# Down weights of a LoRA MLP: seven raw slots instead of three, loaded from the last pair's first slice on

## The chip, the cores and the metric

One core of one Trainium2 chip runs the whole program. The metric is the device time of one execution in microseconds. The kernel before takes 927.15 us (median of 3 runs, 926.75 to 929.46).

## What is computed

x has 128 x 32 rows of 512 columns, read as 32 tiles of 128 rows (four samples of 32 rows each). All is float32. Every sample picks its adapters by an index.

```python
def lora_add(base, inp, A, B):
    t = einsum('bri,bni->bnr', A[idx], inp)
    return base + einsum('bor,bnr->bno', B[idx], t) * 0.5
gate = lora_add(x @ W_gate.T, x, A_gate, B_gate)      # 512 -> 1376, rank 16
up   = lora_add(x @ W_up.T,   x, A_up,   B_up)
act  = silu(gate) * up
x = x + lora_add(act @ W_down.T, act, A_down, B_down) # 1376 -> 512
x = x + einsum('bct,bcd->bdt', x, weights[condition]) # a 32x32 mix of a sample's rows
```

## The kernel before

**Arithmetic.** Every float32 operand is split into a high and a low part: ScalarE copies it into a rounded tile (hi), VectorE subtracts that from the raw data (lo), and TensorE multiplies hi by hi, hi by lo and lo by hi. So each loaded weight or activation passes through a raw slot, then ScalarE, then VectorE.

**Two passes.** The first pass goes over 16 pairs of tiles (PAIRS) and computes act; the second goes over the 32 tiles and computes the down projection, its adapter and the mix. Between them act goes through DRAM (the tensor turned): put sends each transposed piece out, get brings a tile back.

**A pair of the first pass** has three slices of the 1376 columns, q = 0, 1, 2, with 384, 512 and 480 columns (for each of the two tiles i a gate and an up product). TensorE's pair_step (L1209) runs dense products and then the adapter products (adapt, L1205 and L1206) for q = 0 and 2. The middle slice q = 1 is done by middle (L1158) as seven block products over sums of operands. Its fourth product writes a bank that u3 (L904, VectorE) has to read before product(g2, a22, t4) may write it again, and u5 (L908) has to be over before the last product. VectorE's pair_step (L931) orders for the last pair: gated(p, 0), u2, u3, u5, then b(p, i, 2) for both tiles (the lo split of the slice-2 adapter rows, L807, whose count is b_split), then middle(p) (L910). ScalarE's pair_step (L636) has silu(p, 0), p1_out, b(p, i, 2), silu(p, 1, 0), silu_sum.

**The down weights** lie where the gate and up weights were: chunks 0 to 7 (FRONT) in the first columns of wgu_hi and wgu_lo, chunks 8 to 10 in wt_hi and wt_lo. The raw chunks w_down[k], 128 x 512, come through three slots, dn_slots (L120): two halves of s_raw and a part of raw. load_down_pieces (L353) issues them on SyncE, and waits for wd_done k - 2 before chunk k takes a slot again. Chunks 0 to 2 are issued ahead of get(t0) and of the last pair's puts, chunks 3 to 10 after the puts of slices 0 and 1 and after get(t0 + 1), which waits for the last middle product (mul_done ALL - 2).

**Between the passes** ScalarE and VectorE run down_weights(0, FC), a_down(t0), act_t(t0, 0..2), then silu and gated of the last slice, then the first tile_step, which prepares tile 1: act_t, b_down(t0), a_down(t0 + 1). TensorE's down(t0, 0) waits at L1260 for wd_done FC, that is for all eleven chunks. GpSimd issues the gathers in program order: load_a_down(0), load_a_down(1), load_b_down(0), which waits for wd_done FC as its target is s_raw, and then those of the later tiles. Every engine works in the order in which its program stands; a wait holds up all that stands behind it.

Of the kernel before, what the change touches and what calls it, by code (L numbers as in the profile page):

```python
# [11 lines left out]
P = 128  # L12
# [28 lines left out]
def build(nc, x_rows, x_cols, w_gu, w_down, agu_all, ad_all, b_all0, b_all1, b_all2, bd_all, w_mix, chosen,  # L41
# [32 lines left out]
    with ExitStack() as ctx:  # L74
# [3 lines left out]
        def sem(name):  # L78
# [32 lines left out]
        row = sb("row", [P, TILES, SAMPLES + 2], I32)  # L111

# [7 lines left out]
        dn_slots = [s_flat[:, 0:512], s_flat[:, 512:1024], raw[:, 3 * 512:4 * 512]]  # L120
        assert QUADS * TURNED <= 3 * 512
        a_dn_raw = [raw[:, 4 * 512 + SAMPLES * AD * n:4 * 512 + SAMPLES * AD * (n + 1)]
                    .rearrange("p (s n) -> p s n", s=SAMPLES) for n in range(2)]
        xr = [act_sb[:, n, :] for n in range(2)]
# [19 lines left out]

        def at_part(part, tile, b):
            return (at_flat[part][tile.parity][:, P * batches[b].start:P * batches[b].stop]
                    .rearrange("p (c n) -> p c n", n=P))
# [12 lines left out]
        wd_ld = [sem(f"wd_ld{n}") for n in range(3)]  # L160
# [180 lines left out]
        def _(sp):  # L341
# [11 lines left out]
            def load_down_pieces(first, end):  # L353
                for k in range(first, end):
                    n = chunk_rows[k]
                    if k >= 3:
                        sp.wait_ge(wd_done, k - 2)
                    sp.dma_start(dn_slots[k % 3][0:n, :], w_down[k, 0:n, :]).then_inc(wd_ld[k % 3], 16)
# [80 lines left out]
            load_down_pieces(0, 3)  # L439
# [3 lines left out]
            for q in range(2):  # L443
                for i in range(2):
                    put(last, q, i)
# [3 lines left out]
            load_down_pieces(3, FC)  # L449
# [35 lines left out]
        def _(pool):  # L485
# [16 lines left out]
            def load_a_down(t):  # L502
                if t == 0:

                    pool.wait_ge(b_split, ALL)
                if t >= 2:
                    pool.wait_ge(ad_done, t - 1)
                for s in range(SAMPLES):
                    gather(a_dn_raw[t % 2][:, s, :], ad_all, row[:, t, s:s + 1], ad_ld[t % 2])

            def load_b_down(t):
                if t == 0:

                    pool.wait_ge(wd_done, FC)
# [40 lines left out]
        def _(act):  # L555
# [8 lines left out]
            def down_weights(first, end):  # L564
                for k in range(first, end):
                    n = chunk_rows[k]
                    act.wait_ge(wd_ld[k % 3], 16 * (k // 3 + 1))
                    if k == 0:

                        act.wait_ge(up_mm, ALL - 3)  # L570
                    hi(wd(0, k)[0:n, SR:SR + H], dn_slots[k % 3][0:n, :]).then_inc(wd_hi_done, 1)
# [64 lines left out]
            def pair_step(p, more=True, second=False):  # L636
# [20 lines left out]
                else:  # L657
                    silu(p, 1, 0)
# [101 lines left out]
            down_weights(0, FC)  # L760
            a_down(t0, first=True)
            for n in range(NS):
                act_t(t0, n, first=True)
            for i in range(2):
                silu(last, 2, i)
# [12 lines left out]
        def _(dve):  # L778
# [8 lines left out]
            def down_weights(first, end):  # L787
                for k in range(first, end):
                    n = chunk_rows[k]
                    dve.wait_ge(wd_hi_done, k + 1)  # L790
                    lo(wd(1, k)[0:n, SR:SR + H], dn_slots[k % 3][0:n, :], wd(0, k)[0:n, SR:SR + H]).then_inc(wd_done, 1)
# [139 lines left out]
            def pair_step(p, more=True, second=False):  # L931
# [15 lines left out]
                if more:  # L947
                    operand_sums(p + 1, first=second)
                    if second:
                        xt(p + 1)  # L950
                if not second:
                    u3(p)
                    u5(p)
                    if more:
                        xt(p + 1)
                for i in range(2):
                    b(p, i, 2)
# [153 lines left out]
            down_weights(0, FC)  # L1111
            a_down(t0)
            for n in range(NS):
                act_t(t0, n)
            gated(last, 2)
# [15 lines left out]
        def _(pe):  # L1131
# [121 lines left out]
            def down(tile, b, part=slice(None), first=False):  # L1253
                pe.wait_ge(at_done, tile.times(NS, b + 1))
                if b == 0:
                    pe.wait_ge(ad_done, tile.times(1, 1))
                    if first:

                        pe.wait_ge(mul_done, ALL - 2)
                        pe.wait_ge(wd_done, FC)  # L1260
                    else:
                        pe.wait_ge(h_done, tile.times(1, -1))
                for k in batches[b][part]:
                    r = chunk_rows[k]
                    for t, (a, w) in enumerate(((0, 0), (0, 1), (1, 0))):
# [103 lines left out]
```

## Time and profile before

| | |
|---|---|
| median of 3 runs | 927.15 us |
| the profiled execution | 927.07 us |
| its span, first to last instruction | 925.0 us |
| TensorE matmul busy | 892.5 us (96%), 4968 matmuls |
| VectorE / ScalarE / GpSimd busy | 648.0 / 370.1 / 446.1 us |
| DMA | 156.21 MB, mean 169 GB/s |
| mean granted TensorE clock | 0.984 of full speed |

The first pass runs from the start to about 585 us, the second from about 597 to the end. Busy time is that in which an engine executes an instruction; for the matmuls, which are pipelined, the ends are modelled. The granted clock has two levels, 1.2 and 2.4 GHz, given as 0.5 and 1.0. A wait is put down to the instruction or transfer that released it last.

### The profile page before, as it was taken

What the parts mean: (1) busy time and instruction counts of PE and PEld (TensorE: products, weight loads), DVE (VectorE), ACT (ScalarE), POOL (GpSimd) and SP (SyncE); (2) the same over time, 40 slices, a digit from 0 to 9 for tenths busy, and PEclk for the clock granted to TensorE, in tenths of its full rate; (3) what the DMA queues carried; (4) which work ended last, traced back from release to release, by engine and by line L of the source; (5) the groups of instructions that cost most, each with busy time, mean ns of one, the idle gap of its engine ahead of it and who ended that gap; (6) DMA issues with size and microseconds to landing.
All of it is one profiled execution on the core that took longest, in us unless ns stands there. A gap on an engine that the chain in (4) does not pass through costs nothing.

```text
span 925.0 us, 15560 instructions
## 1 busy us (share of the span) xinstructions
PE 892.5 (96%) x4968; PEld 805.5 (87%) x4968; DVE 648.0 (70%) x1195; ACT 370.1 (40%) x691; POOL 446.1 (48%) x423
## 2 busy tenths in 40 slices
PE   8799899999999999999999999499999999999996
PEld 7687788888888888888888888499999999999996
DVE  5767878678678678678678677556666666666664
ACT  5535334334334334334334333433443443443441
POOL 4344345345346345345245244356666666666640
PEclk9899999999999999999999999799999999999998
DMA  8564654554654554654554555677677677677661
GB/s 298 172 202 128 205 160 125 177 153 122 185 155 117 178 155 125 185 157 117 173 167 117 181 161 152 182 189 197 187 198 186 187 195 188 187 195 188 187 171 46
DMA packets 112568, 156.21 MB, mean 169 GB/s; under 512 B 28608, under 2 KB 82496, under 8 KB 112544
## 3 DMA queue, kind: packets, MB, share of 16 engines
q1 hardware_dynamic: 88992, 81.98, 30.1%
q0 software_dynamic: 23552, 73.95, 29.0%
q8 instruction: 11, 0.18, 0.1%
q14 instruction: 13, 0.11, 0.1%
HBM read 124.42 MB, written 31.46 MB: 169 GB/s over the span
## 4 chain that ended last, share of the span: by engine, by line
PE 89%; DMA 3%; DVE 3%; POOL 2%; issue 2%; ACT 1%; SPq 0%; DVEq 0%; ACTq 0%; POOLq 0%
PE ps L1267 30%; PE ps L1144 11%; PE ps L1146 11%; PE ps L1145 11%; PE ps L1174 5%; PE ps L1176 5%; PE ps L1175 5%; PE ps L1205 4%; PE ps L1206 4%; POOL raw L487 2%; DMA s_raw<-in_w_down 1%; DMA raw<-in_b_all,row 1%; PE ps L1290 1%; PE ps L1278 1%; PE ps L1292 1%
## 5 line engine op out<-in xcount | busy, mean ns | idle before, releaser
L487 POOL DMA_INDIRECT raw<-in_b_all,row x96 | 107.1, 1115 | 259.7 <-DVE b_gu L807 245.4
L1144 PE MATMUL ps<-wgu_hi,xt_hi 128*128 128x480 f32 (+2 forms) x544 | 204.1, 375 | 5.4 <-DVE wgu_lo L780 5.4
L1146 PE MATMUL ps<-wgu_hi,xt_lo 128*128 128x480 f32 (+2 forms) x544 | 204.0, 375 | 0.0
L1145 PE MATMUL ps<-wgu_lo,xt_hi 128*128 128x480 f32 (+2 forms) x544 | 203.5, 374 | 0.0
L487 POOL DMA_INDIRECT raw<-in_agu_all,row x128 | 138.4, 1081 | 56.2 <-issue 53.5
L487 POOL DMA_INDIRECT raw<-in_ad_all,row x128 | 132.8, 1038 | 44.4 <-issue 39.8
L807 DVE SCALAR_TENSOR_TENSOR b_gu<-raw,of_lo,b_gu 128x1024 fp32r<-128x1024 f32 (+2 forms) x96 | 109.7, 1170 | 54.4 <-ACT b_gu L557 54.4
L557 ACT ACTIVATE b_gu<-raw 128x1024 fp32r<-128x1024 f32 (+2 forms) x96 | 91.1, 966 | 103.2 <-DMA raw<-in_b_all,row 103.0
L1144 PEld LDWEIGHTS ps<-wgu_hi,xt_hi 128*128 128x128 f32 x544 | 102.5, 188 | 21.2 <-issue 6.2
L1145 PEld LDWEIGHTS ps<-wgu_lo,xt_hi 128*128 128x128 f32 x544 | 102.5, 188 | 15.7
L1146 PEld LDWEIGHTS ps<-wgu_hi,xt_lo 128*128 128x128 f32 x544 | 102.4, 188 | 14.5
L557 ACT ACTIVATE tt_hi<-tt_raw 128x256 fp32r<-128x256 f32 (+1 forms) x64 | 23.3, 365 | 161.0 <-DVE tt_raw L829 91.4
L1205 PE MATMUL ps<-b_gu,tt_hi 128*128 128x512 f32 (+2 forms) x192 | 72.8, 379 | 6.4 <-DVE tt_lo L780 6.3
L487 POOL DMA_INDIRECT s_raw<-in_bd_all,row x32 | 36.8, 1149 | 77.4 <-DVE b_gu L807 62.4
L1206 PE MATMUL ps<-b_gu,tt_lo 128*128 128x512 f32 (+2 forms) x192 | 72.3, 377 | 0.0
L609 ACT ACTIVATE act_sb<-ps 128x384 f32<-128x384 f32 (+2 forms) x82 | 44.1, 545 | 68.9 <-PE ps L1206 68.9
L851 DVE STREAM_TRANSPOSE blocks<-act_sb 128x512 f32<-128x512 f32 (+1 forms) x96 | 63.9, 665 | 6.9 <-DMA turned<-blocks 2.4
L1267 PE MATMUL ps<-wgu_hi,wt_hi 128*128 128x320 f32 (+1 forms) x256 | 55.9, 300 | 11.6 <-DVE wt_lo L780 11.6
L1267 PE MATMUL ps<-wgu_lo,wt_hi 128*128 128x320 f32 (+1 forms) x256 | 56.0, 300 | 0.0
L1267 PE MATMUL ps<-wgu_hi,wt_lo 128*128 128x320 f32 (+1 forms) x256 | 55.5, 298 | 0.0
L1267 PE MATMUL ps<-wgu_hi,xt_lo 128*128 128x256 f32 (+1 forms) x256 | 54.5, 294 | 0.0
L1267 PE MATMUL ps<-wgu_hi,xt_hi 128*128 128x256 f32 (+1 forms) x256 | 54.4, 293 | 0.0
(129 smaller groups left out, 1833.6 us busy)
## 6 DMA issues: line engine op xcount, KB each, us to landing
turned<-blocks SPq DMA_DIRECT2D x64, 256.0 KB
raw<-turned SPq DMA_DIRECT2D x64, 176.0 KB, 4.1
sums<-turned SPq DMA_DIRECT2D x64, 176.0 KB, 4.3
raw<-in_x_cols SPq DMA_DIRECT2D x16, 512.0 KB, 4.9
act_sb<-in_x_rows SPq DMA_DIRECT2D x32, 256.0 KB
out<-act_sb SPq DMA_DIRECT2D x32, 256.0 KB, 2.6
turned<-blocks SPq DMA_DIRECT2D x32, 192.0 KB
sums<-in_w_gu SPq DMA_DIRECT2D x9, 256.0 KB, 4.7
```

The costliest lines, as they stand in the source:

```text
L487: return nc.gpsimd.indirect_dma_start(to, None, rows, bass.IndirectOffsetOnAxis(at, 0)).then_inc(sem, 16)
L557: return nc.scalar.activation(dst, src, ACT.Copy)
L807: return nc.vector.scalar_tensor_tensor(dst, src, of_lo[:, 0:1], dst.bitcast(F32), ALU.mult, ALU.subtract)
L851: nc.vector.transpose(blocks[:, i, :, 0:n, :].rearrange("p k c j -> p c k j"), act_sb[:, slot_of(q, i), 0:P * n].rearrange("p (c k j) -> p ...
L1144: nc.tensor.matmul(ps, x_hi, w_hi, start=(c == 0), stop=False)
L1145: nc.tensor.matmul(ps, x_hi, w_lo, start=False, stop=False)
L1146: last = nc.tensor.matmul(ps, x_lo, w_hi, start=False, stop=(with_a and c == HC - 1))
L1174: nc.tensor.matmul(ps, a_hi[c], b_hi[c], start=first and c == 0, stop=False, skip_group_check=not first)
L1175: nc.tensor.matmul(ps, a_hi[c], b_lo[c], start=False, stop=False, skip_group_check=not first)
L1205: nc.tensor.matmul(ps, tt_hi[:, i, g, :], rows, start=alone, stop=False, skip_group_check=done)
L1206: nc.tensor.matmul(ps, tt_lo[:, i, g, :], rows, start=False, stop=True, skip_group_check=done).then_inc(up_mm if g else gate_mm, 1)
L1267: last = nc.tensor.matmul(d_banks[tile.parity][half][:, 0:cols.stop - cols.start], at_part(a, tile, b)[0:r, k - batches[b].start, :], wd(w ...
```

## The change

The raw down weights get seven slots: the three of before, two in a new tile more_raw, and two in raw, at columns that hold the adapter rows b_raw of the first pass until the last b_split. The first of these two (slot 5) also lies over the raw slot of the A_down rows of odd tiles. The eleven chunks become twelve pieces: of chunks 0 to 7 the first 448 columns each (pieces 0 to 7; 448 is where the first slice's columns of wgu end), the last 64 columns of all eight in one piece (piece 8), then chunks 8 to 10 whole (pieces 9 to 11).

- SyncE issues pieces 0 to 4 where chunks 0 to 2 were. After the puts of the last pair's slice 0 it waits for the last b_split and issues pieces 5 to 11, five of them behind wd_done 1 to 5; then come the puts of slice 1 and get(t0 + 1).
- ScalarE splits pieces 0 to 4 inside the last pair, after b(p, i, 2) and ahead of silu(p, 1, 0), once slice 0's products are done; pieces 5 to 8 after the pair, then a_down(t0) and act_t(t0, 0..1), then pieces 9 to 11.
- VectorE does the same; in the last pair it has b(p, i, 2) ahead of u3 and u5 and pieces 0 to 4 behind them.
- GpSimd's load_a_down(1) now waits for all twelve pieces (wd_done DN).
- TensorE's first down waits for nine pieces, and ahead of chunks 8, 9 and 10 for the tenth, eleventh and twelfth.

```diff
@@ -109,6 +109,7 @@
         ident = sb("ident", [P, P])
         rows_of = sb("rows_of", [P, 3], I32)
         row = sb("row", [P, TILES, SAMPLES + 2], I32)
+        more_raw = sb("more_raw", [P, 2, 512])
         td_own, tdt_raw = t_own[:, 0], tt_raw[:, 0]
@@ -117,10 +118,13 @@
         h_hi, h_lo, b_dn = (later[:, H * n:H * (n + 1)] for n in range(3))
         s_flat = s_raw[:].rearrange("p o n -> p (o n)")
         at_raw = (raw[:, 0:QUADS * TURNED], sums[:].rearrange("p s n -> p (s n)")[:, 0:QUADS * TURNED])
-        dn_slots = [s_flat[:, 0:512], s_flat[:, 512:1024], raw[:, 3 * 512:4 * 512]]
+        dn_slots = [s_flat[:, 0:512], s_flat[:, 512:1024], raw[:, 3 * 512:4 * 512], more_raw[:, 0], more_raw[:, 1]]
         assert QUADS * TURNED <= 3 * 512
         a_dn_raw = [raw[:, 4 * 512 + SAMPLES * AD * n:4 * 512 + SAMPLES * AD * (n + 1)]
                     .rearrange("p (s n) -> p s n", s=SAMPLES) for n in range(2)]
+        a_dn_end = 4 * 512 + 2 * SAMPLES * AD
+        dn_slots += [raw[:, 4 * 512 + SAMPLES * AD:4 * 512 + SAMPLES * AD + 512], raw[:, a_dn_end:a_dn_end + 512]]
         xr = [act_sb[:, n, :] for n in range(2)]
         b_dn_raw = [s_flat[:, 512 * n:512 * (n + 1)] for n in range(2)]
         mix_raw = sb("mix_raw", [P, P])
@@ -142,6 +146,27 @@
                 return (wgu_hi, wgu_lo)[part][:, k // HC, k % HC, 0:W_DN]
             return dn_tails[part][:, W_DN * (k - FRONT):W_DN * (k - FRONT + 1)]
+        early = AC + starts[1] - SR
+        dn_pieces = [(k, slice(0, early)) for k in range(FRONT)] + [None] + [(k, slice(0, H)) for k in range(FRONT, FC)]
+        DN = len(dn_pieces)
+        dn_slot_no = [0, 1, 2, 3, 4, 5, 6, 0, 1, 2, 3, 4]
+        assert H - early <= 512 // FRONT and DN == len(dn_slot_no)
+        def wd_piece(part, n):
+            if dn_pieces[n] is None:
+                return (wgu_hi, wgu_lo)[part][:, :, :, SR + early:SR + H]
+            k, cols = dn_pieces[n]
+            return wd(part, k)[0:chunk_rows[k], SR + cols.start:SR + cols.stop]
+        def dn_raw(n):
+            to = dn_slots[dn_slot_no[n]]
+            if dn_pieces[n] is None:
+                return to.rearrange("p (g c n) -> p g c n", g=2, c=HC)
+            k, cols = dn_pieces[n]
+            return to[0:chunk_rows[k], cols]
         def at_part(part, tile, b):
             return (at_flat[part][tile.parity][:, P * batches[b].start:P * batches[b].stop]
                     .rearrange("p (c n) -> p c n", n=P))
@@ -157,7 +182,7 @@
         rows_set = sem("rows_set")
         row_done = sem("row_done")
         w_ld = [sem(f"w_ld{n}") for n in range(10)]
-        wd_ld = [sem(f"wd_ld{n}") for n in range(3)]
+        wd_ld = [sem(f"wd_ld{n}") for n in range(7)]
         wt_ld = [sem(f"wt_ld{n}") for n in range(4)]
         wt_set = sem("wt_set")
         wt_hi_done = sem("wt_hi_done")
@@ -351,11 +376,15 @@
                 sp.dma_start(slot(n), pieces[n][2]).then_inc(w_ld[slot_no[n]], 16)
             def load_down_pieces(first, end):
-                for k in range(first, end):
-                    n = chunk_rows[k]
-                    if k >= 3:
-                        sp.wait_ge(wd_done, k - 2)
-                    sp.dma_start(dn_slots[k % 3][0:n, :], w_down[k, 0:n, :]).then_inc(wd_ld[k % 3], 16)
+                for n in range(first, end):
+                    if n >= 7:
+                        sp.wait_ge(wd_done, n - 6)
+                    if dn_pieces[n] is None:
+                        source = w_down[0:FRONT, :, early:H].rearrange("(g c) p n -> p g c n", g=2)
+                    else:
+                        k, cols = dn_pieces[n]
+                        source = w_down[k, 0:chunk_rows[k], cols]
+                    sp.dma_start(dn_raw(n), source).then_inc(wd_ld[dn_slot_no[n]], 16)
             def load_blocks(c):
@@ -436,17 +465,20 @@
             sp.wait_ge(xt_done, PAIRS)
             for i in range(2):
                 sp.wait_ge(agu_done[i], PAIRS)
-            load_down_pieces(0, 3)
+            load_down_pieces(0, 5)
             for i in range(2):
                 sp.wait_ge(put_done[i], 16 * NS)
             get(t0, first=True)
-            for q in range(2):
-                for i in range(2):
-                    put(last, q, i)
+            for i in range(2):
+                put(last, 0, i)
+            sp.wait_ge(b_split, ALL)
+            load_down_pieces(5, DN)
+            for i in range(2):
+                put(last, 1, i)
             sp.wait_ge(mul_done, ALL - 2)
             get(t0 + 1, first=True)
-            load_down_pieces(3, FC)
             for i in range(2):
                 put(last, 2, i)
             sp.wait_ge(turned, ALL)
@@ -503,6 +535,9 @@
                 if t == 0:
                     pool.wait_ge(b_split, ALL)
+                if t == 1:
+                    pool.wait_ge(wd_done, DN)
                 if t >= 2:
                     pool.wait_ge(ad_done, t - 1)
                 for s in range(SAMPLES):
@@ -511,7 +546,7 @@
             def load_b_down(t):
                 if t == 0:
-                    pool.wait_ge(wd_done, FC)
+                    pool.wait_ge(wd_done, DN)
                 if t >= 2:
                     pool.wait_ge(bd_done, t - 1)
                 gather(b_dn_raw[t % 2], bd_all, row[:, t, SAMPLES:SAMPLES + 1], bd_ld[t % 2])
@@ -562,13 +597,11 @@
                     hi(pieces[n][0], slot(n)).then_inc(w_hi_done, 1)
             def down_weights(first, end):
-                for k in range(first, end):
-                    n = chunk_rows[k]
-                    act.wait_ge(wd_ld[k % 3], 16 * (k // 3 + 1))
-                    if k == 0:
-                        act.wait_ge(up_mm, ALL - 3)
-                    hi(wd(0, k)[0:n, SR:SR + H], dn_slots[k % 3][0:n, :]).then_inc(wd_hi_done, 1)
+                for n in range(first, end):
+                    act.wait_ge(wd_ld[dn_slot_no[n]], 16 * (1 + n // 7))
+                    act.wait_ge(up_mm, ALL - 5 if n < FRONT else ALL - 3)
+                    hi(wd_piece(0, n), dn_raw(n)).then_inc(wd_hi_done, 1)
             def xt(p, first=False):
                 act.wait_ge(xt_ld, p.times(16, 16))
@@ -655,6 +688,8 @@
                     for i in range(2):
                         silu(p, 1, i)
                 else:
+                    if not more:
+                        down_weights(0, 5)
                     silu(p, 1, 0)
                     silu_sum(p)
                 if more:
@@ -757,10 +792,12 @@
                 mix(tile, first=first)
             t0 = Step(0, 0)
-            down_weights(0, FC)
+            down_weights(5, FRONT + 1)
             a_down(t0, first=True)
-            for n in range(NS):
+            for n in range(2):
                 act_t(t0, n, first=True)
+            down_weights(FRONT + 1, DN)
+            act_t(t0, 2, first=True)
             for i in range(2):
                 silu(last, 2, i)
             tile_step(t0, first=True)
@@ -785,10 +822,9 @@
                     lo(pieces[n][1], slot(n), pieces[n][0]).then_inc(w_done, 1)
             def down_weights(first, end):
-                for k in range(first, end):
-                    n = chunk_rows[k]
-                    dve.wait_ge(wd_hi_done, k + 1)
-                    lo(wd(1, k)[0:n, SR:SR + H], dn_slots[k % 3][0:n, :], wd(0, k)[0:n, SR:SR + H]).then_inc(wd_done, 1)
+                for n in range(first, end):
+                    dve.wait_ge(wd_hi_done, n + 1)
+                    lo(wd_piece(1, n), dn_raw(n), wd_piece(0, n)).then_inc(wd_done, 1)
             def xt(p):
                 for i in range(2):
@@ -948,13 +984,19 @@
                     operand_sums(p + 1, first=second)
                     if second:
                         xt(p + 1)
+                if not more:
+                    for i in range(2):
+                        b(p, i, 2)
                 if not second:
                     u3(p)
                     u5(p)
-                    if more:
-                        xt(p + 1)
-                for i in range(2):
-                    b(p, i, 2)
+                if more and not second:
+                    xt(p + 1)
+                if more:
+                    for i in range(2):
+                        b(p, i, 2)
+                else:
+                    down_weights(0, 5)
                 if second:
                     gated(p, 1)
                 else:
@@ -1108,10 +1150,12 @@
                 mix(tile)
             t0 = Step(0, 0)
-            down_weights(0, FC)
+            down_weights(5, FRONT + 1)
             a_down(t0)
-            for n in range(NS):
+            for n in range(2):
                 act_t(t0, n)
+            down_weights(FRONT + 1, DN)
+            act_t(t0, 2)
             gated(last, 2)
             tile_step(t0, first=True)
             tile_step(t0 + 1, second=True)
@@ -1257,11 +1301,13 @@
                     if first:
                         pe.wait_ge(mul_done, ALL - 2)
-                        pe.wait_ge(wd_done, FC)
+                        pe.wait_ge(wd_done, FRONT + 1)
                     else:
                         pe.wait_ge(h_done, tile.times(1, -1))
                 for k in batches[b][part]:
                     r = chunk_rows[k]
+                    if first and k >= FRONT:
+                        pe.wait_ge(wd_done, k + 2)
                     for t, (a, w) in enumerate(((0, 0), (0, 1), (1, 0))):
                         for half, cols in enumerate(halves(tile)):
                             last = nc.tensor.matmul(d_banks[tile.parity][half][:, 0:cols.stop - cols.start],
```

## Rows read from the trace of the kernel before

**Rows 1.** Cores, span and mean granted clock.

```profile
core 0: 925.0 us, clock 0.984
```

**Rows 2.** Waits: who waited <- for whom: us in total, times, longest.

```profile
PE ps L1267 <- DVE wt_lo L780: 11.6, 1, 11.6
...
POOL s_raw L487 <- DVE wt_lo L780: 14.3, 1, 14.3
```

**Rows 3.** Timeline, TensorE, between the passes: start, us, engine, line, operation.

```profile
584.87 0.38 PE L1206 MATMUL ps<-b_gu,tt_lo 128*128 128x480 f32 x1
596.83 0.85 PE L1267 MATMUL ps<-wgu_hi,wt_hi 128*128 128x320 f32 x2 [11.58 <-DVE wt_lo L780]
...
601.19 0.43 PE L1267 MATMUL ps<-wgu_hi,wt_hi 128*128 128x320 f32 x2
...
607.57 0.43 PE L1267 MATMUL ps<-wgu_hi,xt_hi 128*128 128x256 f32 x2
```

**Rows 4.** Windows: busy PE, PEld, DVE, ACT, POOL, then PEclk, DMA share, GB/s.

```profile
586.00:588.00 2.00, 0.00 (x0) 0.00 (x0) 1.79 (x3) 1.08 (x2) 0.00 (x0) 0.84 0.18 42
...
600.00:602.00 2.00, 2.00 (x14) 2.00 (x14) 2.00 (x5) 0.68 (x3) 1.70 (x2) 0.75 0.83 212
```

**Rows 5.** Timeline, SyncE: loads of raw down weights.

```profile
553.20 0.98 SPq L358 DMA_DIRECT2D s_raw<-in_w_down  x2
...
579.54 0.91 SPq L358 DMA_DIRECT2D s_raw<-in_w_down  x2
...
590.48 1.11 SPq L358 DMA_DIRECT2D s_raw<-in_w_down  x2
```

**Rows 6.** Timeline, ScalarE: first and last splits.

```profile
574.04 1.14 ACT L557 ACTIVATE wgu_hi<-s_raw 128x512 fp32r<-128x512 f32 x2
...
593.26 1.15 ACT L557 ACTIVATE wt_hi<-s_raw 128x512 fp32r<-128x512 f32 x2 [1.79 <-DMA s_raw<-in_w_down]
```

**Rows 7.** Timeline, VectorE, the last pair: u3, both b, L915, last turn, two splits.

```profile
567.12 0.69 DVE L904 TENSOR_TENSOR sums<-ps,sums 128x512 f32<-128x512 f32 x1 [1.98 <-PE ps L1176]
...
568.45 2.34 DVE L807 SCALAR_TENSOR_TENSOR b_gu<-raw,of_lo,b_gu 128x960 fp32r<-128x960 f32 x2
572.18 0.69 DVE L915 TENSOR_TENSOR sums<-ps,sums 128x512 f32<-128x512 f32 x1 [1.39 <-PE ps L1206]
...
575.95 0.71 DVE L851 STREAM_TRANSPOSE blocks<-act_sb 128x512 f32<-128x512 f32 x1
...
585.81 1.37 DVE L780 TENSOR_TENSOR wgu_lo<-s_raw,wgu_hi 128x512 fp32r<-128x512 f32 x2 [7.36 <-ACT wgu_hi L557]
```

**Rows 8.** Timeline, all engines, around the last pair's u3.

```profile
567.99 1.01 ACT L557 ACTIVATE b_gu<-raw 128x960 fp32r<-128x960 f32 x1 [1.97 <-DMA raw<-in_b_all,row]
...
568.30 0.39 PE L1174 MATMUL ps<-wt_hi,xt_hi 128*128 128x512 f32 x1
```

**Rows 9.** Windows, same columns as rows 4: DMA in the last pair.

```profile
554.00:556.00 2.00, 2.00 (x11) 1.64 (x10) 0.62 (x2) 0.42 (x1) 0.00 (x0) 1.00 1.00 280
...
560.00:562.00 2.00, 2.00 (x12) 1.91 (x12) 1.78 (x3) 0.99 (x2) 1.72 (x1) 1.00 0.10 25
```

**Rows 10.** Timeline, GpSimd: A_down gathers and the B_down gather behind four.

```profile
577.70 0.96 POOL L487 DMA_INDIRECT raw<-in_ad_all,row  x1 [0.30 <-issue]
...
598.51 0.94 POOL L487 DMA_INDIRECT raw<-in_ad_all,row  x1 [0.30 <-issue]
...
604.09 0.94 POOL L487 DMA_INDIRECT s_raw<-in_bd_all,row  x1 [0.30 <-issue]
```

**Rows 11.** DMA issues: out<-in, queue, count, us from issue to landing.

```profile
mix_in<-in_w_mix,row POOLq DMA_INDIRECT x32, 2.6
s_raw<-in_bd_all,row POOLq DMA_INDIRECT x32, 3.5
```

**Rows 12.** Windows, TensorE alone: busy (count), PEclk, DMA share, GB/s.

```profile
94.00:96.00 2.00, 0.01 (x1) 0.96 0.83 171
```

**Rows 13.** Timeline, TensorE: an earlier wait.

```profile
95.98 0.79 PE L1144 MATMUL ps<-wgu_hi,xt_hi 128*128 128x512 f32 x1 [3.58 <-DVE wgu_lo L780]
```

## The prediction, made before the changed kernel had run

> **What bounds the kernel now.** I read the cores' view first: one core, a span of 925.0 us [rows 1]; the profiled execution took 927.07 us, 2.07 us outside the span, and the median of the runs is 927.15, so the sum is made against 927.07. TensorE is busy for 96% of the span, so only its gaps can give time back. The view of waits shows one large one: 11.6 us before the first L1267 matmul [rows 2], between the last adapter matmul of the first pass (584.87 + 0.38 = 585.25) and the first matmul of the second (596.83) [rows 3]. The gap has a tail. The granted clock is 0.84 in 586 to 588, at 1.2 GHz after that, and 0.75 in 600 to 602, which puts the return to 2.4 GHz near 601.0, 4.2 us after work restarted [rows 4]. The first tile takes 607.57 - 596.83 = 10.74 us [rows 3]. At full clock 24 pairs of matmuls take 607.57 - 601.19 = 6.38 us, 0.266 a pair; the tile has 33 pairs, 8.8 us. So the tail costs 1.95 us, and **gap and tail together 13.5 us**: the most that can be won.
>
> Why the gap: the eleven raw chunks go through three slots. SyncE sends three at 553.20, and the next three at 579.54, because the step is queued behind the puts and tile 1's get; and the last two at 590.48, behind the freeing of their slots [rows 5]. ScalarE splits the first at 574.04, but the last two only from 593.26, 2.8 us after their issue [rows 6]: round trips of transfer and split, which run on after TensorE is dry.
>
> **Part 1, seven slots and early splits: what goes.** In the new kernel five pieces of 448 columns go out near 553, and ScalarE and VectorE split them before the last pair's middle slice is evaluated. All that pieces 5 to 11 then need is the end of the last b_split and wd_done 1 to 5. VectorE's split of two raw tiles of 512 columns takes 1.37 us at most [rows 7], some 0.62 each in a row of several, 0.55 for 448 columns. No round trip is left behind the last matmul if the times below hold.
>
> **Part 2, the reordered VectorE work: what is added.** For the last pair the two b(p, i, 2) now stand ahead of u3 and u5. u3 ran at 567.12 [rows 7], and TensorE's product(g2, a22, t4), which waits for u3_done, began at 568.30 [rows 8]. The second b's raw rows land only at 567.99, its ScalarE half takes 1.01 [rows 8], and its VectorE half 1.17 (2.34 for two) [rows 7]: 567.99 + 1.01 + 0.05 + 1.17 = 570.2. Then u3 takes 0.69, done near 570.9. Queued behind the second b on VectorE are u3, u5, five splits and the whole middle(p); TensorE waits for the first two. So **TensorE stands from 568.3 to 570.9, +2.6 us**. u5 ends near 571.5, inside the product that runs to 572.3, so it adds nothing. This is not hidden by anything: all later work of the first pass moves by 2.6, and its last matmul to 587.85. The extra 361 kB of early raw weights (five of 229 kB for three of 262) is queued ahead of this gather; at the 280 GB/s of 554 to 556 that is 1.3 us, but the queues are nearly empty in 560 to 562 (share 0.10) [rows 9], so I take 0 and keep 0 to 1.3 for the range.
>
> **Part 3, the splits around the middle.** ScalarE's five (0.5 each from 569.0) end at 571.6, before its silu, which now has its gate at 574.3. VectorE's five run from 571.5 to 574.3; its next operation L915 waits for TensorE until 572.18 + 2.6 = 574.8 [rows 7]. Both are covered by TensorE's own shift; without this cover the five would cost up to 2.8. SyncE sends pieces 5 and 6 at 570.3 and the others as wd_done reaches 1 to 5, the last at 574.4. Queued behind them are put(last, 1, i), whose data is turned only at 577.9, and tile 1's get, which waits for mul_done until 578.5 in any case: no cost. At 2.8 us from issue to use, all land by 577.7. ScalarE begins its next splits when silu_sum is over, at 574.04 + 2.6 = 576.7 [rows 6], VectorE of the middle at 575.95 + 0.71 + 2.6 = 579.3 [rows 7]. VectorE is the later: four splits 2.3, a_down 0.9 (ends 582.5), two act_t 1.2 (the first done at 583.1), three splits 1.9, so wd_done reaches 12 at **T = 585.5**, and act_t 2 at 586.1. The first tile needs wd_done 9 (581.6), ad_done and at_done 1 (583.1), all ahead of 587.85, with 4.7 us to spare. So the gap and with it the clock's tail vanish, and tile 0 ends at 587.85 + 8.8 = 596.65, where it ended at 607.57.
>
> **Part 4, the gathers moved on GpSimd's queue.** load_a_down(1) no longer runs right behind load_a_down(0) but waits for wd_done 12, since slot 5 lies over its target; load_b_down(0) and all later gathers are queued behind it. Before, the queue had 14.3 us of idle time there [rows 2]. Four gathers start to next start take 604.09 - 598.51 = 5.6 us, or 5.0 at 0.96 + 0.30 each when nothing disturbs them [rows 10]; a B-down gather lands 3.5 us after its issue [rows 11]. ScalarE splits b_down(0) before a_down(1), and from landing to ad_done 2 there are 0.6 + 0.6 + 0.1 + 0.6 + 0.3 = 2.2. So ad_done 2 comes at 585.5 + 5.0 to 5.6 + 3.5 + 2.2 = 596.2 to 596.8, and TensorE wants it at 596.65. No slack is left: stall 0 to 0.2, I take 0.2; for the range up to 2.5, if gathers take 1.7 each beside the put and get traffic.
>
> **Part 5, the piece of 64-column strips.** It has 1024 rows of 256 bytes, a form that the trace doesn't show. Lower end: a 256 kB load, 2.8 us to use [rows 5, 6]. Upper end: a mix gather of 128 rows of 128 bytes lands in 2.6 [rows 11]; scaled whole by eight times the rows it is 20.8. I take the lower, the form with its number of bytes. ScalarE wants the piece at 578.2, 5.5 us after its issue at 572.7, and 4.7 us more are spare. The Trainium skill (DMA: Bandwidth & Descriptors, Specifications and Why small descriptors are slow) speaks against this piece: line rate wants 512 bytes or more, and a 256-byte descriptor carries 27% overhead in the engine. By that, an estimate, the transfer would be about a fourth longer, 0.7 us on a piece with 4.7 to spare, and the time is 916.3 by either.
>
> **Sum.** -11.6 (gap) - 1.95 (tail) + 2.6 (u3) + 0.2 (ad_done 2) = -10.75: 927.07 - 10.75 = 916.3. The second pass behind it is as before, so nothing gives it back; the end of the kernel moves as a block.
>
> **Rivals.** *(a) The new stall also drops the clock.* The clock fell 2.1 us after the last matmul at 585.25 (0.84 in 586 to 588) [rows 4], but 3.5 us after that of 92.4 (0.96 in 94 to 96) [rows 12, 13]. The stall of 2.6 lies between these. If it falls, half speed lasts as after the gap, 4.2 us, a loss of 2.1: 918.4. *(b) GpSimd's queue becomes the bound.* T or the gathers come later by 1 to 3 us, tile 1 waits that much, and with a wait of 3 the clock may go too: 917.3 to 921. For it: zero slack; against: the rows give it no more than 0.2. *(c) The 256-byte rows.* If the strips scale with their rows, they land at L = 572.7 + 20.8 = 593.5. From L to T there are 5.1 us, and from T to ad_done 2 another 11.0, so tile 1 starts at 609.6 instead of 607.57: 929.1, **slower**. It decides from L = 591.5, 18.8 us after issue. Against it: 128 short rows take as long as 256 kB in long ones [rows 5, 6, 11], so most of those 2.6 us is no matter of rows. *(d) The change doesn't do what it says*: were the early pieces held up in ScalarE's queue by the second b, as VectorE's are, they still run in TensorE's shadow; were all splits only done after the middle, T would be 2.8 later and tile 1 with it, 919.1.
>
> **How the numbers follow.** Forecast 916.3, chance 0.62, its own range 915.3 to 917.3. (a) 0.15, (b) 0.12, (d) 0.04, (c) 0.03, 0.04 for what I haven't seen (half of it no change). Low end: the 0.2 gone and 0.8 for the reading of the terms and for run to run; high end: (a) with the 1.3 of gather delay and part of (b), 920.2. Measurement can tell about 0.3% here, 2.8 us: faster 0.94, same 0.03, slower 0.03.
>
> **What would show it.** Right: no idle time ahead of L1267, but one of 2.6 us ahead of the L1174 product released by L904; first L1267 near 587.9, tile 1 near 596.7; the clock at 1.00 from 584 to 604. Wrong: a wait on wgu_lo (a_down) at tile 1 of over 1 us (b); 0.5 in the clock after the L1174 stall (a); ScalarE or VectorE idle on the strips' load past 584 (c); u3 done before the second b (part 2 falls, and the time would be 913.7).

## The result, and the profile after

The changed kernel takes 921.2 us (median of 6 runs, 918.76 to 923.3), the kernel before 927.9 beside it: a ratio of 0.9921, 95% interval 0.9904 to 0.9937, 0.8% faster. A second series (again) gives 922.2 against 929.1, ratio 0.9924 (0.9905 to 0.9943). The forecast was 916.3, its range 915.3 to 920.2: the direction held, but the gain is 6.7 to 7.0 us instead of 10.8, and the time lies above the range. Two executions of the later series, one of the kernel before (5010.77 us) and one of best (2263.64), lie far above all others of their kernels and are left out of the medians and ratios here.

The page of the profiled execution, 918.76 us long (its lines on the span, busy time and granted clock):

```profile
span 916.0 us, 15575 instructions
...
PE 890.5 (97%) x4968; PEld 803.5 (88%) x4968; DVE 646.8 (71%) x1196; ACT 369.4 (40%) x692; POOL 445.6 (49%) x423
...
PEclk9899999999999999999999999999999999999999
```

The dip in the clock at slice 28 is gone, and so is the gap of [rows 3]. The timeline of TensorE at the border of the passes, and at the two waits that are there now (in brackets the idle time and its releaser):

```profile
572.05 0.50 PE L1218 MATMUL ps<-wt_hi,xt_hi 128*128 128x512 f32 x1 [3.40 <-DVE sums L940]
...
588.80 0.38 PE L1250 MATMUL ps<-b_gu,tt_lo 128*128 128x480 f32 x1
589.01 0.42 PE L1313 MATMUL ps<-wgu_hi,wt_hi 128*128 128x320 f32 x2
...
599.65 0.50 PE L1313 MATMUL ps<-wgu_hi,xt_hi 128*128 128x256 f32 x2 [1.70 <-DVE wt_lo L817]
```

The first down matmul follows the last adapter matmul with no gap: 11.6 us [rows 2] became nothing. In its place stand a wait of 3.40 us for u3 (L940 is the old L904) inside the last pair's middle slice, and one of 1.70 at tile 1 for the low part of its A_down rows. VectorE's timeline shows why u3, now at 571.32, is late against the 567.12 of [rows 7] (both b stand in front of it), and ScalarE's what the b waited for, their gathered rows:

```profile
568.98 2.42 DVE L843 SCALAR_TENSOR_TENSOR b_gu<-raw,of_lo,b_gu 128x960 fp32r<-128x960 f32 x2 [3.64 <-ACT b_gu L592]
571.32 0.68 DVE L940 TENSOR_TENSOR sums<-ps,sums 128x512 f32<-128x512 f32 x1
```

```profile
567.94 1.00 ACT L592 ACTIVATE b_gu<-raw 128x960 fp32r<-128x960 f32 x1 [4.15 <-DMA raw<-in_b_all,row]
569.14 1.00 ACT L592 ACTIVATE b_gu<-raw 128x960 fp32r<-128x960 f32 x1 [0.20 <-DMA raw<-in_b_all,row]
```

GpSimd's timeline, for the wait at tile 1:

```profile
587.08 0.94 POOL L519 DMA_INDIRECT raw<-in_ad_all,row  x1 [10.15 <-DVE wt_lo L817]
...
592.08 1.34 POOL L519 DMA_INDIRECT s_raw<-in_bd_all,row  x1 [0.30 <-issue]
```

and ScalarE's first use of what that last gather brought:

```profile
596.99 0.63 ACT L592 ACTIVATE b_gu<-s_raw 128x512 fp32r<-128x512 f32 x1 [6.15 <-DMA s_raw<-in_bd_all,row]
```

VectorE ends the last split, and so wd_done reaches 12, at 587.0; the first gather starts at 587.08, the four A_down gathers take 5.0 us, the B_down rows are there 4.9 us after the gather's issue (592.08 to 596.99), and the splits end at 599.4. Behind tile 1 the second pass runs as before.

### The profile page after: what moved, and what is told of

It reads as the page before. It is cut to its first block, busy times and chain, and to the rows that moved or that the text cites. A ratio compares the mean times of both kernels' runs of the same rounds, so it can differ in the third digit from the quotient of the medians.

```text
span 916.0 us, 15575 instructions
## 1 busy us (share of the span) xinstructions
PE 890.5 (97%) x4968; PEld 803.5 (88%) x4968; DVE 646.8 (71%) x1196; ACT 369.4 (40%) x692; POOL 445.6 (49%) x423
## 4 chain that ended last, share of the span: by engine, by line
PE 87%; DVE 3%; DMA 3%; POOL 3%; issue 2%; ACT 1%; DVEq 0%; ACTq 0%; POOLq 0%
PE ps L1313 30%; PE ps L1188 11%; PE ps L1190 11%; PE ps L1189 11%; PE ps L1218 5%; PE ps L1220 5%; PE ps L1219 5%; PE ps L1249 4%; PE ps L1250 4%; POOL raw L519 3%; DMA raw<-in_b_all,row 2%; PE ps L1324 1%; PE ps L1338 1%; PE ps L1336 1%; PE ps L1325 1%
## 5 line engine op out<-in xcount | busy, mean ns | idle before, releaser
L1313 PE MATMUL ps<-wgu_hi,xt_hi 128*128 128x256 f32 (+1 forms) x256 | 54.5, 294 | 1.7 <-DVE wt_lo L817 1.7
L1313 PE MATMUL ps<-wgu_lo,wt_hi 128*128 128x320 f32 (+1 forms) x256 | 55.3, 297 | 0.0
L1313 PE MATMUL ps<-wgu_hi,wt_hi 128*128 128x320 f32 (+1 forms) x256 | 55.0, 295 | 0.0
L1313 PE MATMUL ps<-wgu_hi,wt_lo 128*128 128x320 f32 (+1 forms) x256 | 54.9, 295 | 0.0
L1313 PE MATMUL ps<-wgu_hi,xt_lo 128*128 128x256 f32 (+1 forms) x256 | 54.5, 294 | 0.0
```

Source lines behind the costliest of these rows:

```text
L1313: last = nc.tensor.matmul(d_banks[tile.parity][half][:, 0:cols.stop - cols.start], at_part(a, tile, b)[0:r, k - batches[b].start, :], wd(w ...
```

## A measure that leaves the head out

Whole executions of one kernel spread by 4 us and more. Much of this lies ahead of anything that the change touches. I take as a marker the end of the product before product(g2, a22, t4), at 568.3 in the kernel before. In the thirteen profiles here it lies between 567.9 and 570.6. (The time at 1.2 GHz in the first 110 us is between 6.8 and 13.6 us, but it isn't what orders the markers: best has 13.6 and the earliest, 567.9, bestu3 has 6.8 and 569.5.) Span less marker leaves this out. Behind the marker the 2-us windows of the clock also tell how long it was at 1.2 GHz between the marker and the last tile. One line for each kernel, all in us:

| kernel | marker to first L1267/L1313 | wait at tile 1 | wait at the first mix | at 1.2 GHz | marker to end |
|---|---|---|---|---|---|
| before | 28.5 | 0 | 0.3 | 13.6 (gap included) | 356.7 |
| changed, first profile | 20.5 | 1.7 | 0 | 0 | 347.5 |
| changed, second profile (again) | 21.4 | 2.4 | 0 | 6.8 | 350.9 |
| order | 16.8 | 5.2 | 0 | 3.4 | 348.5 |
| gather | 23.7 | 0 | 3.2 | 10.2 | 354.0 |
| getlate | 21.0 | 2.9 | 0 | 6.8 | 350.3 |
| plain8 | 21.5 | 2.9 | 0 | 6.8 | 350.8 |
| early | 21.3 | 2.9 | 0 | 6.8 | 351.4 |
| both | 16.8 | 0 | 4.0 | 3.4 | 347.8 |
| bestu3 | 21.0 | 0 | 0 | 3.4 | 346.3 |
| bestdn | 16.8 | 4.7 | 0 | 6.8 | 349.8 |
| late | 16.8 | 0 | 0 | 0 | 342.5 |
| best | 16.8 | 0 | 0 | 0 | 341.6 |

The columns add up. 16.8 is the path with no wait. Take 341.6, add what the first column has over 16.8, the waits, and half of the time at 1.2 GHz that isn't in the first column already: for the second profile 341.6 + 4.6 + 2.4 + 1.7 = 350.3, measured 350.9. All come out within 0.7 but late (0.9) and the kernel before (1.0). Up to 0.8 of such a rest is the last tile: from its first mix matmul, behind the last wait of 2.22, to the end, the profiles take 4.1 to 5.2 us (best 4.4), with the clock falling around it in each.

## The experiments

### The changed kernel once more (again)

No edit.

> The changed kernel once more. Theory A (the two new waits alone): waits of 3.4 us ahead of L1218 and 1.7 us at tile 1 as in the first profile, 918.8 us within 0.5, in every run. Theory B (on top of them the clock falls in some runs): the median is near 921 again, runs lie between 918.5 and 923.5, and a profile of a slower run shows granted clock 0.5 for some us after one of the two waits, or after a wait in the head.

922.2 us (919.66 to 923.37), ratio 0.9924: theory B. The timeline of TensorE has both waits again, with 2.79 and 2.38 us:

```profile
572.82 0.56 PE L1218 MATMUL ps<-wt_hi,xt_hi 128*128 128x512 f32 x1 [2.79 <-DVE sums L940]
...
602.59 0.51 PE L1313 MATMUL ps<-wgu_hi,xt_hi 128*128 128x256 f32 x2 [2.38 <-DVE wt_lo L817]
```

and the windows (TensorE busy and count, granted clock, DMA share, GB/s) show the clock at 1.2 GHz after each:

```profile
572.00:574.00 2.00, 1.18 (x3) 0.78 0.37 85
574.00:576.00 2.00, 2.00 (x6) 0.50 0.91 222
576.00:578.00 2.00, 2.00 (x9) 0.87 1.04 300
...
602.00:604.00 2.00, 1.41 (x10) 0.96 1.08 244
604.00:606.00 2.00, 2.00 (x10) 0.50 1.10 236
606.00:608.00 2.00, 2.00 (x13) 0.69 1.10 234
```

That is some 3.4 us at half speed each time, 1.7 us lost twice. The fall can come when TensorE is at work again: with two levels only, the 0.96 of 602 to 604 puts it near 603.8, 1.2 us after the wait had ended at 602.59. The first profile, with no fall behind either wait, was the lucky case: from the marker to the end it is 3.4 us shorter than this one, and the runs of both series have their medians 2.4 and 3.4 us above its 918.76.

### u3 ahead of the two b again (order)

```diff
-                if not more:
-                    for i in range(2):
-                        b(p, i, 2)
                 if not second:
                     u3(p)
                     u5(p)
                 if more and not second:
                     xt(p + 1)
-                if more:
-                    for i in range(2):
-                        b(p, i, 2)
-                else:
+                for i in range(2):
+                    b(p, i, 2)
+                if not more:
                     down_weights(0, 5)
```

> Only VectorE's order in the last pair is that of before: u3 and u5 ahead of both b(p, i, 2), the five early splits behind them. If the second b in front of u3 makes the 3.4 us wait, that wait is gone. But GpSimd's gathers then bound tile 1: the five splits no longer hide behind TensorE's wait, the last split comes only some 1.6 us earlier, and tile 1's wait grows from 1.7 to about 3.6 us. Net gain 1.8 us. Rival: the two waits are independent and the gain is the whole 3.4 us.

920.7 us, ratio 0.9913 (0.9895 to 0.9932): 1.4 us less than the changed kernel beside it, near the 1.8 of the first theory and not the 3.4 of its rival. The wait ahead of L1218 is gone, and the one at tile 1 has grown to 5.15, more than the 3.6 expected:

```profile
599.61 0.82 PE L1309 MATMUL ps<-wgu_hi,xt_hi 128*128 128x256 f32 x2 [5.15 <-DVE wt_lo L817]
```

So TensorE's first wait also covered for the gathers. That the number came near is luck in part, as the theory had no term for the clock: against the second profile the wait ahead of L1218 (2.8) and the fall behind it (1.7) went, and the wait at tile 1 grew by 2.8, which leaves 1.7.

### GpSimd waits only for what its targets need (gather)

```diff
                 if t == 1:
 
-                    pool.wait_ge(wd_done, DN)
+                    pool.wait_ge(wd_done, 6)
...
-                if t == 0:
+                if t < 2:
 
-                    pool.wait_ge(wd_done, DN)
+                    pool.wait_ge(wd_done, 8 + t)
```

> Only GpSimd's waits: load_a_down(1) waits for wd_done 6 instead of 12, load_b_down(0) for 8, load_b_down(1) for 9, each what its target needs. If the gathers behind wd_done 12 make tile 1 late, its wait of 1.7 us is gone, the gathers start about 6 us sooner, and the time falls by 1.7 us (more where the clock fell after that wait); the 3.4 us wait stays. Rival: the wait at tile 1 comes from slow landings, then it stays above 1 us.

923.5 us, ratio 0.9935 (0.9912 to 0.9958): no faster, by the medians 1.3 us slower than the changed kernel beside it. The wait at tile 1 is gone as foreseen, but TensorE's timeline has a new one ahead of the first mix:

```profile
574.22 0.80 PE L1218 MATMUL ps<-wt_hi,xt_hi 128*128 128x512 f32 x1 [3.91 <-DVE sums L940]
...
613.53 0.47 PE L1336 MATMUL ps<-b_gu,mix_hi 128*128 128x512 f32 x1 [3.15 <-issue]
```

ScalarE's timeline tells what held it. Its program has act_t of tile 2 ahead of the high part of tile 0's result, and act_t waits for tile 2's get:

```profile
609.48 1.15 ACT L592 ACTIVATE wt_hi<-raw 128x512 fp32r<-128x512 f32 x2 [5.65 <-DMA raw<-turned]
```

SyncE sent that get at 601.25, behind the loads of x and the wait for the last puts, 8.2 us ahead of its first use:

```profile
601.25 2.52 SPq L442 DMA_DIRECT2D raw<-turned  x4
```

### Less queued ahead of the last adapter gathers (getlate)

```diff
             for i in range(2):
                 sp.wait_ge(put_done[i], 16 * NS)
-            get(t0, first=True)
             for i in range(2):
                 put(last, 0, i)
 
             sp.wait_ge(b_split, ALL)
             load_down_pieces(5, DN)
+            get(t0, first=True)
```

> Only tile 0's get moves on SyncE's queue, from behind pieces 0 to 4 to behind pieces 5 to 11: 704 kB less are queued ahead of the last two adapter gathers. If the early raw pieces delay these gathers (the first landed at 567.9 instead of 565.0), the first lands near 565.2 and the second near 568.2, and the wait ahead of L1218 shrinks from 3.4 to about 2.5 us: 0.9 us faster. Rival: the gathers set their own landing, nothing changes ahead of L1218, and the late get makes tile 0 wait.

921.2 us, ratio 0.9923 (0.9904 to 0.9941). ScalarE's timeline has the landings where the theory wants them, with the old kernel's spacing, and TensorE's wait is 2.37 us:

```profile
565.16 1.01 ACT L592 ACTIVATE b_gu<-raw 128x960 fp32r<-128x960 f32 x1 [1.42 <-DMA raw<-in_b_all,row]
568.06 1.00 ACT L592 ACTIVATE b_gu<-raw 128x960 fp32r<-128x960 f32 x1 [1.90 <-DMA raw<-in_b_all,row]
```

This doesn't show that the edit did it, for bestu3 further down has the get and the early pieces queued as in the changed kernel, and the same landings. In the seven profiles with both b ahead of u3, in us:

| | bestu3 | getlate | early | again | plain8 | first profile | gather |
|---|---|---|---|---|---|---|---|
| second b begins on ScalarE, against the marker | -0.35 | -0.34 | 0.0 | 0.0 | 0.1 | 0.6 | 1.2 |
| wait ahead of L1218 | 2.44 | 2.37 | 2.70 | 2.79 | 2.85 | 3.40 | 3.91 |

The wait is the start of the second b plus 2.7 to 2.8 each time: the wait is set by this landing. In the kernel before the second b began at -0.3. What moves it to as much as 1.2 is not shown. The queued traffic, of which the early pieces are the new part, may do it, but no run takes these pieces out, and with the same queue the start varies by 1.6 us. It goes roughly with the mean DMA share in 562 to 566: 0.80 in bestu3, 0.77 in getlate and 0.95 in early, against 1.10 to 1.18 in the other four. In the time the edit doesn't show either (1.0 us of the medians, inside the intervals): the clock fell after this shorter wait too.

### The strips of 64 columns (plain8)

```diff
-                        source = w_down[0:FRONT, :, early:H].rearrange("(g c) p n -> p g c n", g=2)
+                        source = w_down[FRONT].rearrange("p (g c n) -> p g c n", g=2, c=HC)
```

> The changed kernel with piece 8 read as one plain chunk of 2048-byte rows instead of eight strips of 256-byte rows (its values are then those of chunk 8 and not the strips of chunks 0 to 7). The strips landed 5.2 us after issue in the first profile. If strips cost by their rows, the plain piece lands 2 us or more sooner; if the load of the queues sets it, it lands within 1 us of that, and the time is unchanged either way.

One run, 923.4 us. This kernel leaves out the last 64 columns of chunks 0 to 7, and only its times are read. The lists of DMA issues (size, us from issue to landing), the strips of the changed kernel first:

```profile
s_raw<-in_w_down SPq DMA_DIRECT2D x1, 256.0 KB, 5.2
```

```profile
s_raw<-in_w_down SPq DMA_DIRECT2D x1, 256.0 KB, 4.7
```

The 0.5 us between 1024 rows of 256 bytes and 128 rows of 2048 are less than the spread of the strips alone, which landed in 3.2 to 5.7 us in the eleven profiles that have them (3.2 in late, 5.7 in both). So eight times the rows cost little next to the rest, and rival (c), which needed 18.8 us, is out.

### Order and gathers together (both)

The two diffs above.

> VectorE's order of before (u3, u5 ahead of both b) and GpSimd's shorter waits (wd_done 6, 8 and 9) together. If the two waits of 3.4 and 1.7 us are all that is left to win, both vanish: a span near 911 and 913.7 us where the clock falls only in the head. Rival, from the run with the shorter waits alone: what comes next is the mix of tile 0 (L1336), which waits behind the landing of tile 2's get in ScalarE's queue; then that wait of some 2 to 3 us appears and the time is 916 to 918 us.

919.7 us, ratio 0.9895 (0.9877 to 0.9913), above the rival's 916 to 918; in the profile both old waits are gone and its new one is there, with 4.0 us, and the clock fell after it:

```profile
606.01 0.76 PE L1332 MATMUL ps<-b_gu,mix_hi 128*128 128x512 f32 x1 [4.04 <-issue]
```

### And tile 2's get ahead of the last puts (best)

On top of both. SyncE still has to wait for the splits of tile 0 that free the target (at_done), and the last puts stand behind that wait.

```diff
             sp.wait_ge(mul_done, ALL - 2)
             get(t0 + 1, first=True)
+            get(t0 + 2)
             for i in range(2):
                 put(last, 2, i)
...
-                if more:
+                if more and not first:
                     get(tile + 2)
```

> As the one with both edits, and tile 2's get issued right behind tile 1's, ahead of the last puts, instead of behind the wait for all puts. If the mix of tile 0 waits for the late get, this removes that wait: no wait over 0.5 us on TensorE between 110 us and the last tile, clock 1.00 throughout, time 913 to 915 us. If the load of the queues as a whole makes it late, moving one get changes nothing against the kernel with both edits.

**911.5 us (median of five, 910.17 to 913.22), ratio 0.9806 (0.9788 to 0.9824)**, 1.9% faster than the kernel before, 1.2% faster than the changed one and below the 913 to 915 expected. (The 912.0 that an expectation below quotes is the median with the execution of 2263.64 us in it.) The view of TensorE's waits lists what is left over 1 us, all of it in the head or at the last tile:

```profile
PE ps L1246 <- DVE tt_lo L818: 6.8, 3, 5.2
PE ps L1185 <- DVE wgu_lo L818: 5.0, 4, 2.0
PE ps L1333 <- issue: 2.2, 1, 2.2
PE ps L1262 <- POOL ident L563: 1.6, 1, 1.6
PE ps L1321 <- DVE tt_lo L818: 1.4, 1, 1.4
```

and the windows of 4 us from the last pair's middle to tile 1 are full, at full clock:

```profile
568.00:572.00 4.00, 4.00 (x19) 1.00 0.13 34
572.00:576.00 4.00, 4.00 (x20) 1.00 1.09 321
...
596.00:600.00 4.00, 4.00 (x33) 1.00 0.93 214
600.00:604.00 4.00, 4.00 (x29) 1.00 0.35 101
```

SyncE sent the get as soon as its target was free:

```profile
585.28 1.74 SPq L442 DMA_DIRECT2D raw<-turned  x4
```

Against the marker this is 7.8 us earlier than in both (593.88 there). One get is worth 8.2 us in the medians of one chip (919.7 to 911.5), 6.2 behind the marker (4.0 of wait, 1.7 of clock).

### Slots without early splits (late)

On top of best, on ScalarE and, with the same lines, on VectorE:

```diff
-                    if not more:
-                        down_weights(0, 5)
...
-            down_weights(5, FRONT + 1)
+            down_weights(0, FRONT + 1)
```

> As the best version, but the five early splits are not made inside the last pair: ScalarE and VectorE split pieces 0 to 8 after it. Tells slots from early splits. If the seven slots alone take the round trips off the path, nine splits of 0.55 us from 576.6 on are over at 581.7 and the first tile is ready near 584.5, ahead of the last matmul at 585.5: the time is that of the best version within 1 us. If the early splits carry the gain, pieces 5 to 11, which wait for them, are late, a wait of over 2 us stands ahead of the first down matmul, and it is 3 us or more slower.

913.7 us, ratio 0.9835 (0.9817 to 0.9853), 2.2 us above best by the medians, between what the two theories expected, and 0.9 behind the marker, 0.5 of which is the last tile. TensorE still goes from pass to pass without a gap, 16.8 us after the marker. So the seven slots, and raw data that are there in time, are enough to take away the 11.6 us. The early splits, for which the b were put in front of u3, are worth some 0.4 to 2 us more, which these runs don't settle.

### The two new waits, one at a time in the clean kernel (bestu3, bestdn)

best with the change's order on VectorE (bestu3), which is the diff of order undone, and best with the change's waits on GpSimd (bestdn):

```diff
-                    pool.wait_ge(wd_done, 6)
+                    pool.wait_ge(wd_done, DN)
...
-                if t < 2:
-                    pool.wait_ge(wd_done, 8 + t)
+                if t == 0:
+                    pool.wait_ge(wd_done, DN)
```

> The best version (912.0 us) with VectorE's order of the change put back: both b(p, i, 2) ahead of u3 and u5. It prices the first new wait alone. The wait ahead of L1218 comes back with 2.4 to 3.9 us; if the clock falls after it in most runs, 1.7 us or more come on top: 916 to 917.5 us. If the clock is no part of the price: 914.9 to 915.5 us. Rival: the wait only moves slack about, under 1.5 us slower.

> The best version with GpSimd's waits of the change put back: load_a_down(1) and load_b_down(0) behind all twelve pieces. It prices the second part alone. The A_down rows of tile 1 are late again, TensorE waits some 5 us ahead of tile 1 (5.2 in the run with VectorE's order alone), and the clock falls after it: 5 to 8 us slower than the best version, 917 to 920 us. Rival: with tile 2's get out of the way the gathers land sooner and the wait is under 3 us, 915 us.

bestu3 917.8 us, ratio 0.9893 (0.9872 to 0.9915); bestdn 919.8, ratio 0.9920 (0.9898 to 0.9941); against best's 911.5 and 0.9806 from another chip, 6 to 8 us for the first and 8 to 11 for the second, by the medians and by the ratios. Behind the marker they are 4.7 and 8.2. bestu3 is just above the 916 to 917.5 expected where the clock falls, bestdn inside its 917 to 920. Each wait alone gives back much of what the change wins. TensorE's timelines:

```profile
572.06 0.79 PE L1219 MATMUL ps<-wt_hi,xt_hi 128*128 128x512 f32 x1 [2.44 <-DVE sums L941]
```

```profile
598.53 0.82 PE L1310 MATMUL ps<-wgu_hi,xt_hi 128*128 128x256 f32 x2 [4.72 <-DVE wt_lo L818]
```

The clock fell after both, for 3.4 and 6.8 us at 1.2 GHz.

### Tile 2's get early in the changed kernel (early)

Only the get of best.

> The changed kernel with only tile 2's get moved ahead of the last puts. In its trace the mix of tile 0 didn't wait, as the wait at tile 1 comes first and covers it, so the edit alone should be worth nothing: 921 to 922 us, within 1 us of the changed kernel. Rival: the late get costs in the changed kernel too, then it is 2 us or more faster.

921.9 us, ratio 0.9940 (0.9917 to 0.9963), against 0.9924 for the changed kernel. As expected it wins nothing: the same edit that is worth 8.2 us once the other two waits are gone. The three stand one behind the other, and each hides the next.

## Why the prediction was wrong

**Part 1, right.** The gap and the clock's tail, 13.5 us, are gone in every profile. That the slots are enough for it and the early splits are not needed wasn't in Part 1, though rival (d) had no gap either without them; late shows it.

**Part 2, right in its mechanism.** The wait for u3 was put at 2.6. It is 2.44 to 3.91 in the six profiles with this order and the full early traffic (3.40 in the first, 2.79 in the second, median 2.8), and follows the landing of the second b. I took the delay of this landing by the early pieces at 0, with 1.3 as the bound: that the queues were empty in 560 to 562 [rows 9] was no reason, since the added pieces fill just that stretch. The window of the first profile (TensorE busy and count, granted clock, DMA share, GB/s):

```profile
560.00:562.00 2.00, 2.00 (x13) 1.00 1.09 149
```

Whether that is what delays the landing stays open: bestu3 has 1.10 there and no delay against the kernel before.

**Rival (a) was the likely case, and had 0.15.** This is the step that failed most: the forecast put the clock's cost after the new stall at nothing. One gap in the trace had kept full clock for 3.5 us, another only for 2.1, and I took the forecast from the longer. Both are times at which the clock fell with TensorE idle, and in again it fell near 603.8, after TensorE had gone on, so a stall shorter than either is no proof. In the ten profiles of other kernels than before that have any, there are sixteen waits of 1.7 us or more between the marker and the last tile; the clock fell after fourteen. It stayed up in the first profile alone, after its 1.70 and its 3.40. In the usual execution it costs 1.7 us twice, 3.4 us. (The rival had 2.1 for one fall.)

**Part 4, the mechanism right, the term mis-sized.** I took 3.5 us, the median of 32 landings, for a gather that shares its queues with the last puts, the loads of x and tile 2's get. It took 4.9, 5.5 and 5.7 in the first profile, again and order. This landing is what made the wait: in the first profile T came 1.5 us late (587.0 against 585.5), but TensorE wanted tile 1 1.3 later too (597.95 against 596.65), as the longer wait of Part 2 moves both. The wait at tile 1 was 1.7 to 2.9 in the kernels with both new waits, instead of 0.2; 2.5 had been the bound. That is rival (b) in size, with its condition (T or the gathers 1 to 3 us late) met.

**Parts 3 and 5 cost nothing, as forecast, though a term of each was off.** The early splits ended at 575.4 and L915's successor began at 576.1, so TensorE's own wait covered them; T came 1.5 us later than forecast, and TensorE's need for it 1.3 later. The strips were put at 2.8 us from issue to use and landed in 5.2, still in time, as slack covered the difference. By the Trainium skill (DMA: Bandwidth & Descriptors, Why small descriptors are slow) they would take some 0.7 us more than a plain piece, an estimate. The one plain piece took 4.7, which lies inside the 3.2 to 5.7 of the strips, so no run here can tell 0.7 from nothing.

**The sum.** 356.7 behind the marker before and 350.9 in the usual profile after: -5.8. The forecast's -10.75, with 0.2 more for u3 (2.8 against 2.6), 2.2 more at tile 1 (2.4 against 0.2) and 3.4 for the clock, is -4.95. Of the 0.85 left, 0.3 is the kernel before's own wait at the first mix and 0.3 its slower last tile (5.2 us against 4.9 from the last mix matmul on); the rest is not assigned. **The base was one execution**, too: 927.07 was a low one, the medians beside later runs are 927.9 to 929.9.

What stays open: why the clock stayed up after 3.40 us in one execution and fell after 2.37 in another, and what moves the landing of the second b.

## What to carry to other kernels

A change that takes a gap away at the border of two phases moves other things into it: price each wait that it adds with the clock fall behind it, not by its length alone. When a part of an ordered list (the b ahead of u3) goes in front of what TensorE waits for, the latest input of that part becomes TensorE's. After such a change ask of every late wait what it needs: two of the three edits of the best version only replace "all twelve pieces" by the piece that frees the target and take one get out from behind puts that it doesn't depend on; and try them together, since alone each showed 1.4 us at most and together they are worth some 10.

## What the runs showed of the hardware

Between the marker and the last tile, waits of TensorE from 2.37 us on were followed by 3.4 us or more at 1.2 GHz in all cases but one: 2.37 us in getlate fell, 3.40 in the first profile did not. And gathers land by the load of the DMA engines as well as by their size: the same first B_down gather landed in 3.3 to 3.7 us in the four profiles where the DMA share in the 3.5 us behind its issue was 0.24 to 0.65 (before, gather, both, best), and in 4.5 to 6.1 us in the nine where it was 0.82 to 1.12.
